# One-column operations with partition scalars, and a reordered, unrolled last feed-forward phase

**Trace summary.** One profiled execution on the slowest core, in us unless ns is written; L12 is line 12 of the kernel. 1 busy time (PEld: TensorE's weight loads), 2 busy tenths in 40 slices (PEclk: granted clock), 3 DMA queues, 4 the chain that ended last, 5 costly groups with the idle time before them and its releaser, 6 DMA issues.

```text
span 1783.0 us, 29844 instructions
## 1 busy us (share of the span) xinstructions
PE 1674.3 (94%) x9988; PEld 1354.3 (76%) x9988; DVE 1306.1 (73%) x2803; ACT 1044.2 (59%) x2094; POOL 837.2 (47%) x872
## 2 busy tenths in 40 slices
PE   7999999589888999999999999999999999888987
PEld 6999999345446888888889888898888888634443
DVE  4343765189886777797877878787887878689995
ACT  4654554066666656575666656566675656556664
POOL 1111111145456636456463645636455453268786
PEclk9999999699998999999999999999999999999999
DMA  8754666423343231213212123121314121321121
GB/s 289 282 229 176 240 239 254 186 76 105 131 134 129 82 95 48 94 48 133 81 50 92 48 85 131 57 86 47 95 49 154 60 67 51 145 78 54 59 65 42
DMA packets 94073, 203.55 MB, mean 114 GB/s; under 512 B 8336, under 2 KB 42128, under 8 KB 89616
## 3 DMA queue, kind: packets, MB, share of 16 engines
q1 hardware_dynamic: 93968, 202.22, 32.2%
HBM read 157.23 MB, written 44.96 MB: 113 GB/s over the span
## 4 chain that ended last, share of the span: by engine, by line
PE 50%; DVE 9%; POOL 5%; issue 4%; ACT 1%; DVEq 0%; POOLq 0%
PE c_A L65 16%; PE c_D L65 8%; PE c_C L65 5%; PE c_B L65 5%; POOL d_h L979 3%; PE c_B L1366 3%; PE c_C L1366 2%; PE c_C L1357 2%; PE c_D L1357 2%; PE c_A L1357 2%; PE c_B L1357 1%; PE d_ps L830 1%; DVE d_up L1048 1%; DVE d_h_max L1062 1%; PE c_C L1347 1%
## 5 line engine op out<-in xcount | busy, mean ns | idle before, releaser
L1534 ACT ACTIVATE c_probs<-c_probs,c_n_bias,c_q_scale 128x384 f32<-128x384 f32 (+1 forms) x256 | 192.5, 753 | 173.2 <-DVE c_n_bias L1807 171.5
L1679 POOL TENSOR_TENSOR c_k_sse<-c_k_ss,c_consts 128x2 f32<-128x2 f32 x64 | 12.6, 197 | 441.5 <-DVE c_k_ss L1762 441.4
L1818 DVE TENSOR_SCALAR c_probs<-c_probs,c_p_inv 128x384 f32<-128x384 f32 (+1 forms) x256 | 104.7, 452 | 4.6
L65 PE MATMUL c_D<-c_wq_hi,c_xnT_hi 128*128 128x512 f32 x256 | 105.7, 413 | 0.0
L65 PE MATMUL c_D<-c_wq_hi,c_xnT_lo 128*128 128x512 f32 x256 | 100.4, 392 | 0.0
L65 PE MATMUL c_D<-c_wq_lo,c_xnT_hi 128*128 128x512 f32 x256 | 99.8, 390 | 0.0
L1758 DVE TENSOR_TENSOR c_oT_lo<-c_A,c_oT_hi 128x512 fp32r<-128x512 f32 x64 | 44.2, 691 | 73.1 <-ACT c_oT_hi L1548 73.0
L65 PE MATMUL c_A<-c_probsT_hi,c_v_hi 128*128 128x512 f32 x224 | 89.0, 397 | 0.3 <-DVE c_probsT_lo L1758 0.3
L65 PE MATMUL c_A<-c_probsT_hi,c_v_lo 128*128 128x512 f32 x224 | 88.6, 395 | 0.0
L65 PE MATMUL c_A<-c_probsT_lo,c_v_hi 128*128 128x512 f32 x224 | 88.5, 395 | 0.0
L1667 POOL TENSOR_TENSOR c_q_rows<-c_q_a,c_q_b 128x512 f32<-128x512 f32 x64 | 83.0, 1297 | 6.9 <-POOL c_q_b L1663 3.8
(11 more groups left out here) (300 smaller groups left out, 5917.5 us busy)
## 6 DMA issues: line engine op xcount, KB each, us to landing
a_ffn_raw<-in_ffn_w SPq DMA_DIRECT2D x8, 3072.0 KB, 17.1
a_ffn_raw<-in_ffn_w SPq DMA_DIRECT2D x8, 2496.0 KB, 10.7
c_raw_xn<-xnT SPq DMA_DIRECT2D x64, 256.0 KB, 3.4
c_raw_ctx<-in_ctxT SPq DMA_DIRECT2D x32, 512.0 KB, 4.9
c_x_res<-xw SPq DMA_DIRECT2D x32, 512.0 KB, 3.7
xw<-c_y SPq DMA_DIRECT2D x32, 512.0 KB, 3.1
ffn_ternary<-a_ffn_out SPq DMA_DIRECT2D x4, 1536.0 KB, 14.7
ffn_ternary<-a_ffn_out SPq DMA_DIRECT2D x4, 1248.0 KB, 8.7
```

Of the source, the lines that this page charges most:

```text
L65: mm = pe.matmul(out, a, b, start=(k == 0), stop=(k == n - 1))
L1534: ins = act.activation(probs[:, u, j, 0:kb * P], probs[:, u, j, 0:kb * P], ACT.Exp, bias=n_bias[:, u, j:j + 1], scale=q_scale[:, u // 2, h ...
L1818: ins = dve.tensor_scalar(row, row, p_inv[:, u, j:j + 1], None, ALU.mult)
```

**Old kernel.**

| | us |
|---|---|
| median of 3 runs | 1786.92 (1786.41 to 1789.39) |
| the profiled execution's own time | 1784.73 |
| its span in the profile | 1783.0 |
| phase d in the span, about | 1560 to 1783 |
| TensorE busy | 1674.3 (94%) |
| VectorE busy | 1306.1 (73%) |
| ScalarE busy | 1044.2 (59%) |
| GpSimd busy | 837.2 (47%) |

**Reference program.**

```python
def bit_linear(x, w, b):
    gamma_x = jnp.clip(jnp.max(jnp.abs(x), axis=-1, keepdims=True), 1e-05, None)
    scale_x = 127.0 / gamma_x
    x_dq = jnp.clip(jnp.round(x * scale_x), -128.0, 127.0) / scale_x
    ...
    gamma_w = jnp.clip(jnp.mean(jnp.abs(w)), 1e-05, None)
    w_dq = jnp.clip(jnp.round(w / gamma_w), -1.0, 1.0) * gamma_w
    ...
    return jnp.einsum('bsd,hd->bsh', x_ste, w_ste) + b
gate = jax.nn.silu(bit_linear(x, gate_w, gate_b))
val = bit_linear(x, val_w, val_b)
return bit_linear(gate * val, out_w, out_b)
...
x = x + _L0_xattn_ref(_layernorm(x, axis=-1), ctx_2048, ctx_2048, ...)
x = x + _L0_ffn_ref(_layernorm(x, axis=-1), ...)
x = x + _L1_xattn_ref(_layernorm(x, axis=-1), ctx_2048, ...)
x = x + _L1_ffn_ref(_layernorm(x, axis=-1), ...)
```

**Change tried.** Three one-column operations of both feed-forward phases (h_top, x_dq, h_dq) become `tensor_scalar` with a partition scalar in place of `tensor_tensor`. In phase d, VectorE reads the down product (y) and computes h_dq before x_dq and the input chain; TensorE transposes the first 8 blocks of hq between gate half 1 and up half 1, and ScalarE evicts them between the two silus; the last tile's hq is made by VectorE instead of GpSimd; and the loop over tiles is written out. The full diff:

```diff
--- before.py
+++ after.py
@@ -734,13 +734,14 @@
 
     def run(eng, tile):
 
+        if biased:
+            for n in range(NT + 1):
+                tile(n, n)
+            return
         for n in range(3):
             tile(n, n)
-        with eng.Fori(3, NT - 2 if biased else B_LOOP_END) as n:
+        with eng.Fori(3, B_LOOP_END) as n:
             tile(n, 3)
-        if biased:
-            for n in range(NT - 2, NT + 1):
-                tile(n, n)
 
     def parts(k):
 
@@ -799,6 +800,11 @@
             for c in range(KC):
                 mm = pe.transpose(area[2][:, :].bitcast(BF16)[:, c * P:c * P + P], xq[:, c * P:c * P + P], ident_b[:, :])
             mm.then_inc(full["xqT"], 1)
+
+        def hq_T(first, end):
+            for c in range(first, end):
+                mm = pe.transpose(area[0][:, :].bitcast(BF16)[:, c * P:c * P + P], hq[:, c * P:c * P + P], ident_b[:, :])
+            return mm
 
         def first_x_T():
             pe.wait_ge(ident_ready, 1)
@@ -830,15 +836,19 @@
                                 mm = pe.matmul(area[2 * half_no + a][:, q * 512:q * 512 + Q4], xqT[:, c, :],
                                                w[:, c, col:col + Q4], start=(c == 0), stop=(c == KC - 1))
                         mm.then_inc(full[name], 1)
+                        if a == 0 and half_no == 1 and biased and mid:
+                            pe.wait_ge(hs["hq"], 2 * n - 1)
+                            pe.wait_ge(done["gate"], 2 * n + 1)
+                            hq_T(0, 8).then_inc(full["hqT_lo"], 1)
             if mid:
-                pe.wait_ge(hs["hq"], 2 * n)
-                if front:
-                    pe.wait_ge(done["gate"], 2 * n + 1)
-                for c in range(HC):
-                    mm = pe.transpose(area[0][:, :].bitcast(BF16)[:, c * P:c * P + P], hq[:, c * P:c * P + P], ident_b[:, :])
-                    if c == 7:
-                        mm.then_inc(full["hqT_lo"], 1)
-                mm.then_inc(full["hqT"], 1)
+                if not (front and biased):
+                    pe.wait_ge(hs["hq"], 2 * n - 1 if biased else 2 * n)
+                    if front:
+                        pe.wait_ge(done["gate"], 2 * n + 1)
+                    hq_T(0, 8).then_inc(full["hqT_lo"], 1)
+                if biased:
+                    pe.wait_ge(hs["hq"], 2 * n)
+                hq_T(8, HC).then_inc(full["hqT"], 1)
             if next_x:
                 pe.wait_ge(done["gate"], 2 * n + 2)
                 x_T(n + 1)
@@ -902,6 +912,12 @@
             act.wait_ge(full["xqT"], n + 1)
             act.copy(flat(xqT), area[2][:, :].bitcast(BF16)[:, 0:D]).then_inc(done["xqT"], 1)
 
+        def evict_hqT_lo(n, k):
+            act.wait_ge(full["hqT_lo"], n)
+            if k > 1:
+                act.wait_ge(full["y"], n - 1)
+            act.copy(hqT[:, 0:8, :].rearrange("p a b -> p (a b)"), area[0][:, :].bitcast(BF16)[:, 0:1024]).then_inc(done["hqT_lo"], 1)
+
         def tile(n, k, between=None):
             front, mid, late, next_x, prep = parts(k)
             if front:
@@ -917,11 +933,11 @@
                         act.activation(hid(gate, half_no), halves(area[2 * half_no]), ACT.Silu, scale=x_dq[:, 0:1]).then_inc(done["gate"], 1)
                     if half_no == 0 and between is not None:
                         between()
+                    if half_no == 0 and biased and mid:
+                        evict_hqT_lo(n, k)
             if mid:
-                act.wait_ge(full["hqT_lo"], n)
-                if k > 1:
-                    act.wait_ge(full["y"], n - 1)
-                act.copy(hqT[:, 0:8, :].rearrange("p a b -> p (a b)"), area[0][:, :].bitcast(BF16)[:, 0:1024]).then_inc(done["hqT_lo"], 1)
+                if not (front and biased):
+                    evict_hqT_lo(n, k)
                 act.wait_ge(full["hqT"], n)
                 act.copy(hqT[:, 8:HC, :].rearrange("p a b -> p (a b)"),
                          area[0][:, :].bitcast(BF16)[:, 1024:HC * P]).then_inc(done["hqT_hi"], 1)
@@ -984,7 +1000,7 @@
                 if k == 1:
                     pool.wait_ge(loaded["bias"], 16 * 3)
                 pool.tensor_tensor(x_res[:, :], x_res[:, :], down_b[:, :], ALU.add).then_inc(res_ready, 1)
-            if front:
+            if front and not (biased and k == NT - 1):
                 for half_no in range(2):
                     pool.wait_ge(hs["hq_f"], 2 * n + half_no + 1)
                     if half_no == 0 and k > 0:
@@ -1028,7 +1044,7 @@
             dve.reciprocal(x_inv[:, :], x_step[:, :]).then_inc(ln["inv"], 1)
 
         def dequant_x(n):
-            dve.tensor_tensor(x_dq[:, :], x_step[:, :].broadcast_to([P, 2]), w_scale[:, 0:2], ALU.mult).then_inc(ln["dq"], 1)
+            dve.tensor_scalar(x_dq[:, :], w_scale[:, 0:2], x_step[:, :], None, ALU.mult).then_inc(ln["dq"], 1)
 
         def first_scale():
             x_scale(0, 0)
@@ -1088,6 +1104,11 @@
                     dve.wait_ge(done["y"], n)
                     moments_of(lny, y_stats, y_moments, y, n)
 
+        def dequant_h(n, after_y):
+            if after_y:
+                dve.wait_ge(done["y"], n)
+            dve.tensor_scalar(h_dq[:, :], h_step[:, :], w_scale[:, 2:3], None, ALU.mult).then_inc(hs["dq"], 1)
+
         def tile(n, k):
             front, mid, late, next_x, prep = parts(k)
             if front:
@@ -1104,7 +1125,7 @@
             if front:
                 h_max_of(n, 1)
                 dve.wait_ge(hs["max"], 2 * n + 2)
-                dve.tensor_tensor(h_top[:, :], h_max[:, 0:1], h_max[:, 1:2], ALU.max).then_inc(hs["top"], 1)
+                dve.tensor_scalar(h_top[:, :], h_max[:, 0:1], h_max[:, 1:2], None, ALU.max).then_inc(hs["top"], 1)
                 dve.wait_ge(hs["top"], n + 1)
                 if k > 0:
                     dve.wait_ge(hs["dq"], n)
@@ -1113,15 +1134,24 @@
                 if k > 0:
                     dve.wait_ge(hs["hq_f"], 2 * n)
                 dve.reciprocal(h_inv[:, :], h_step[:, :]).then_inc(hs["inv"], 1)
+            if biased:
+                y_of_last(n, k)
+                if front:
+                    dequant_h(n, mid)
             if next_x:
                 dequant_x(n + 1)
             if prep:
                 x_scale(n + 2, 2)
-            y_of_last(n, k)
-            if front:
-                if mid and biased:
-                    dve.wait_ge(done["y"], n)
-                dve.tensor_tensor(h_dq[:, :], h_step[:, :], w_scale[:, 2:3], ALU.mult).then_inc(hs["dq"], 1)
+            if not biased:
+                y_of_last(n, k)
+                if front:
+                    dequant_h(n, False)
+            if biased and k == NT - 1:
+                for half_no in range(2):
+                    dve.wait_ge(hs["hq_f"], 2 * n + half_no + 1)
+                    if half_no == 0:
+                        dve.wait_ge(full["hqT"], n)
+                    dve.tensor_scalar(hid(hq, half_no), hid(h, half_no), MAGIC, None, ALU.subtract).then_inc(hs["hq"], 1)
         return lambda: x_moments(0), first_scale, lambda: x_moments(1), lambda: x_scale(1, 1), lambda: run(dve, tile), tile, yn_of_last, y_of_last
     p = FfnProgram()
     p.full, p.done, p.stored, p.storedT = full, done, stored, storedT
```

**Forecast.** The last phase's loop, closed by VectorE and GpSimd in turn, was taken as the bound. Some 13 tiles at 1.0 us gave 13 us, plus 2.5 at the end, about 15.5 us saved: 1771.5 us, range 1764 to 1780.

**After the run.** Run time went down by 0.72%.

| | median us | ratio to before, 95% interval |
|---|---|---|
| before (4 runs) | 1786.66 (1784.45 to 1789.39) | |
| after (4 runs) | 1774.87 (1769.41 to 1776.61) | 0.9928 [0.9903, 0.9954] |

The account below looks back on a forecast made before the run.

Parts of the forecast that it names:

- The holds and their removal: Last phase, VectorE's top (0.74 us) and h_dq (0.77 us): partition-scalar forms take about 0.16 us, saving 0.58 and about 0.55 us.
- The steady tile: Last phase, one h product on GpSimd to the next: 12.94 us falls to about 11.9, counted as 1.0 us per tile.
- Reading y ahead moves 0.75 us without removing any: Last phase, VectorE's order: reading y before the input chain shifts 0.75 us within the loop and saves nothing.
- Unrolling gives or costs little: Last phase, loop over tiles written out: little gain or loss, no size given.
- The end: Last tile: last down product some 3 us sooner, less 0.5 us for transposes put ahead of up, 2.5 us in all.
- The hq part: Last tile: hq on VectorE behind each ScalarE half, with split transposes, brings the last down product some 3 us sooner.
- The first feed-forward phase gains nothing: First feed-forward phase: no gain, since its next step waits for the same hq.
- The feared way to a slower kernel: Normalisation of x slips behind GpSimd's hq: 1.9 us per tile lost against 1.0 saved, 1796 us; chance of slower 0.06.

**Why the prediction was right in its direction and nearly in its size.**

**What caused the measured outcome.** In phase d, the last feed-forward phase, two one-column tensor_tensor operations of VectorE with both inputs in SBUF, the maximum's top (h_top) and the dequantisation factor h_dq, were held until a running GpSimd operation ended: 0.74 and 0.77 us for work of 0.16 us, both on the loop that VectorE and GpSimd close each tile. The change takes both holds away, and that is the main cause of the 12 to 13 us. The runs show it. Phase d took 215.40 us before. With split transposes, VectorE's last hq and the written-out loop, but both holds left in, it took 215.40 us again, 2.9 us less at the end and 2.5 us more in tiles 3 to 14 (ratio to before 0.9988). With the one-column forms added it took 202.33 us (ratio 0.9932), and with y read ahead as well 202.23 us, which is the whole change (ratio 0.9928). With the forms alone it took 209.13 us (ratio 0.9964): some half of the gain comes from them alone. These lengths of phase d are from one profiled execution of each kernel; the ratios are of timed runs.

Of the two holds, h_dq's seems to be the costlier one. With the whole change but for the forms, h_top was held again for 0.73 us and h_dq, moved by reading y ahead to a moment in which GpSimd is idle, was not: phase d took 204.94 us, 2.7 us more than the whole change and 10.5 us less than with both holds. In that comparison y is read earlier too, so the 10.5 us are not h_dq's hold alone for certain.

The Trainium skill has this rule on the page "SBUF — State Buffer", section "Who interferes with whom": a VectorE instruction with two SBUF inputs contends with GpSimd's reads, and the second to issue blocks until the first is done, while one with a single SBUF input outside the two-port modes does not contend. The traces agree: before, h_top ended at 1715.04 us and GpSimd's residual addition at 1715.02 us; after, h_top took 0.21 us beside it.

**The holds and their removal.** The prediction expected the new forms to take 0.16 us, free of GpSimd. They are free of it, and they take 0.21 us, 0.05 us more than the old form unheld. The third operation, x_dq, was never held, and its new form only lengthened it, from 142 to 218 ns.

**The steady tile.** The prediction took a tile of phase d, from one h product on GpSimd to the next, from 12.94 to 11.9 us, 1.0 us for each of 13 tiles. This is the step that was mis-sized: it fell to 12.32 us, 0.62 us, which is 8 us for 13 tiles. VectorE's side lost its two holds, but GpSimd's own round became the limit, and it is longer than with the lengths of before: the hq pair takes 4.04 us instead of 3.75, held up by the normalisation of x that reading y ahead moved beside it (with the input chain put back ahead of y the pair took 3.75 us), and the product pair 4.87 us instead of 4.75. Without the two the round would be 12.32 - 0.29 - 0.12 = 11.91 us, the predicted tile. In front of its product GpSimd is now idle for only 0.17 us. Why the product pair is longer is not shown: the up half comes later behind the split transposes, which would fit, but with the split taken out the pair took 4.72 and 5.18 us by turns and the tile 12.43 us.

**"Reading y ahead moves 0.75 us without removing any."** Only half right. In the finished kernel it is worth nothing (phase d took 202.33 us without it, 202.23 us with it), since without it TensorE's gate half waits 0.66 us for y and GpSimd's product pair spreads by 0.28 us, and with it the hq pair is stretched by 0.29 us. But with the old forms kept it took phase d from 215.40 to 204.94 us: it moves h_dq to a moment in which GpSimd is idle (0.16 us in the old form, against 0.84 us), and reads y earlier. That the hold is what counts is argued from the order being worth nothing once the forms have removed it; no run parts the two. The two parts of the change are two remedies for one hold, and the prediction counted only one.

**"Unrolling gives or costs little."** Wrong once the hold is gone. In the loop, h_dq's hold covered the loop's turn, the branch from one pass to the next; with the forms alone a gap of 0.44 us appeared on VectorE at every turn, and writing the loop out took the tile from 12.53 to 12.28 us.

**The end.** Expected were some 3 us from making the last hq on VectorE behind each ScalarE half, less 0.5 us for the transposes put ahead of up. From the last tile's first product to the last y it fell from 20.13 to 16.06 us, 4.1 us, and the tile before it grew by 0.17 us. The hq part was right: the down product starts 3.99 us behind ScalarE's scaling instead of 7.25 us, 3.3 us sooner. What the prediction did not have is that ScalarE's scaling itself comes 1.2 us sooner behind the first product (6.60 us instead of 7.79 us), as the last tile's two products now follow each other without the 1.20 us of idle time between them. The down product took back 0.4 us of it (4.68 against 4.30 us). With the split and VectorE's last hq taken out of the change, the end took 19.69 us.

**The first feed-forward phase gains nothing.** That it gains nothing came true: its h_dq fell from 879 to 182 ns, and the next operation's idle time grew from 10.4 to 20.2 us in all. The reason given, that the next step waits for the same hq, is only part of it: the wait for GpSimd's hq grew from 3.3 to 7.2 us, but that for TensorE's product from 1.8 to 8.7 us. From its first to its last h product it took 171.5 us before and 174.0 us after, and 172.8 to 174.1 us in the profiles of all the other kernels, with the forms or without.

**The feared way to a slower kernel** was that the normalisation of x, a tensor_scalar of 512 columns, would slip behind GpSimd's hq and be held. It is real, and it was close. In the steady tiles after, the normalisation starts 0.10 us ahead of hq, not 0.3 us as estimated, since y now waits 0.21 us for GpSimd's residual addition, which the prediction left out. So GpSimd is the one held, by 0.3 us. In one early tile of the kernel with y ahead but without the split it did slip: the normalisation took 2.13 us instead of 0.54 us, in a tile of 15.68 us in which TensorE's granted clock had been 0.50 for 4 us and more and y came late. That it never slipped in the profiled execution of the kernel after was by a margin of 0.10 us, so in part luck.

In all, 13 + 2.5 us were predicted and 12 to 13 us came. From tile 0 to tile 15 it was 9.1 us instead of 13 (a steady tile too optimistic by 0.4 us), and at the end 4.1 us instead of 2.5, so two errors in part cancelled. The 9.1 us also hold 2.45 us of the first three tiles, in which the granted TensorE clock was 0.50 for some 6.8 us before and some 3.4 us after; how much of that is the change's is open.

**What to carry to other kernels.**

Look for very short VectorE operations whose time in the trace is a multiple of their size, and see whether they end with a GpSimd operation: here such a hold was removed by a one-column form with one tensor input and a partition scalar, or by a place in which GpSimd is idle, and doing both paid little more than one of them (phase d took 202.33, 204.94 and 202.23 us). At 512 columns the same form was held (2.13 us instead of 0.54 us). Before adding up what is saved on one engine of a loop, add up the round of the other engine with the lengths that its operations will have beside the new neighbours. Parts of a change that look worthless alone (a written-out loop, an earlier transpose) may be worth something only behind the wait that hides them.

**What the runs showed of the hardware that was not expected.**

- The hold works both ways and costs the one that comes second: a normalisation of 0.54 us that began 0.10 us ahead of GpSimd's hq pair made the pair 0.30 us longer (4.04 us against 3.74 to 3.75 us).
- The turn of the loop cost VectorE 0.44 us between two operations, and nothing behind a held one: with h_dq held until 1705.75 us, gate was recorded as starting at 1705.67 us.
- A one-column tensor_scalar with a partition scalar takes 0.21 us, with immediates 0.15 us, and the unheld one-column tensor_tensor 0.16 us.
- The last down product, of 16 matmuls, took 4.68 us, against 3.62 us in the steady tiles. TensorE's granted clock was 0.50, its 1.2 GHz level, in the first 2.1 us of it (until about 1760.4 us) and 1.00, its 2.4 GHz level, behind that, after TensorE had waited 4.22 us for VectorE's hq; the first weight loads were 0.43 us apart. In the kernel before, the wait for hq was 5.84 us, the clock 0.50 until about 1775.4 us, and the product took 4.30 against 3.63 us.
